# Softplus with two sums on TensorE, one GpSimd multiply per state, and rings of three

## The edit

Softplus before was (max(delta, 0) + e), then (w - 1) minus that, then log(w) minus that, with e = exp(-|delta|) and w = 1 + e: three instructions of VectorE. After, the weights of delta are halved, so that the bank holds delta/2; TensorE adds |delta|/2 to it (that gives max(delta, 0)) and then a rounding term, (w + 1) + e with w = -1 - e, by matmuls with the identity; VectorE makes that term and adds log(1 + e) at the end, two instructions. On ScalarE the log and w move to between the decays of tiles 2 to 5. On GpSimd the two multiplies of three tiles become one of six. The buffers dbu and h get three places instead of two. The last softplus tiles of a chunk come one step later.

```diff
-DELTA_AT = {2 * k: k for k in range(KT)}
+DELTA_AT = {0: 0, 2: 1, 4: 2, 7: 3, 9: 4, 11: 5}
+H_RING, DBU_RING = 3, 3
...
             def state(g):
-                for half in range(2):
-                    ks = slice(half * HALF, (half + 1) * HALF)
-                    pool.wait_ge(du_ready, KT * c + (half + 1) * HALF)
-                    wait(pool, scanned, KT * (g - 2) + (half + 1) * HALF)
-                    pool.tensor_tensor(dbu[:, g % 2, ks, :], du[:, c % 2, ks, :], b, ALU.mult).then_inc(dBu_ready, 1)
+                pool.wait_ge(du_ready, KT * (c + 1))
+                wait(pool, scanned, KT * (g - DBU_RING + 1))
+                pool.tensor_tensor(dbu[:, g % DBU_RING, :, :], du[:, c % 2, :, :], b, ALU.mult).then_inc(dBu_ready, 1)
...
+            def minus_one_plus_exp(m, i):
+                act.wait_ge(exp_neg_done, KT * m + i + 1)
+                act.activation(ww[:, i % 2, :], ee[:, i % 2, :], ACT.Copy, bias=-1.0, scale=-1.0).then_inc(one_plus_exp, 1)
             def log_of_sum(m, i):
-                act.wait_ge(one_plus_exp, item + 1)
-                wait(act, dt_ready, item - 1)
-                act.activation(ll[:, i % 2, :], ww[:, i % 2, :], ACT.Ln).then_inc(ln_done, 1)
+                act.wait_ge(exp_neg_done, KT * m + i + 1)
+                act.activation(ll[:, i % 2, :], ee[:, i % 2, :], ACT.Ln, bias=one).then_inc(ln_done, 1)
...
                         scale_block(g - 1, k - 2)
+                    if k == 2 and (made := piece(g, LOG_AT)):
+                        log_of_sum(*made)
+                    if k == 3 and (made := piece(g, LOG_AT)):
+                        minus_one_plus_exp(*made)
...
                 if made := piece(g, ABS_EXP_AT):
                     abs_of_delta(*made)
-                if made := piece(g, LOG_AT):
-                    add_one(*made)
                 if is_state(g + 1):
                     decay(g + 1, 1)
                 if made := piece(g, ABS_EXP_AT):
                     exp_of_abs(*made)
-                if made := piece(g, LOG_AT):
-                    log_of_sum(*made)
...
+            dve.tensor_scalar(wdl[:, :], wdl[:, :], 0.5, None, ALU.mult)
...
-                dve.scalar_tensor_tensor(delta, delta, 0.0, ee[:, i % 2, :], ALU.max, ALU.add).then_inc(softplus_head, 1)
...
-                dve.scalar_tensor_tensor(delta, ww[:, i % 2, :], -1.0, delta, ALU.add, ALU.subtract).then_inc(softplus_rest, 1)
+            def keep_rounding(m, i):
+                dve.wait_ge(one_plus_exp, KT * m + i + 1)
+                dve.scalar_tensor_tensor(cr[:, i % 2, :], ww[:, i % 2, :], 1.0, ee[:, i % 2, :], ALU.add, ALU.add) \
+                    .then_inc(rounding_kept, 1)
             def finish_softplus(m, i):
-                dve.wait_ge(softplus_rest, item + 1)
+                dve.wait_ge(softplus_added, 2 * (item + 1))
-                dve.tensor_tensor(dt[:, m % 2, i, :], ll[:, i % 2, :], delta_bank(m, i)[:, :], ALU.subtract) \
-                    .then_inc(dt_ready, 1)
+                dve.tensor_tensor(dt[:, m % 2, i, :], delta_bank(m, i)[:, :], ll[:, i % 2, :], ALU.add).then_inc(dt_ready, 1)
             def scan(g, k):
-                dve.wait_ge(dBu_ready, 2 * g + k // HALF + 1)
+                dve.wait_ge(dBu_ready, g + 1)
                 if k == 0:
-                    wait(dve, h_turned, TB * (g - 1))
-                    wait(dve, carry_kept, g - 1)
+                    wait(dve, h_turned, TB * (g - H_RING + 1))
+                    wait(dve, carry_kept, g - H_RING + 1)
...
             for g in STEPS:
+                for k in range(KT):
+                    if is_state(g):
+                        scan(g, k)
+                    if k == 3 and (made := piece(g, FINISH_AT)):
+                        finish_softplus(*made)
+                if made := piece(g, LOG_AT):
+                    keep_rounding(*made)
...
+            def add_to_delta(m, i, made, part):
+                pe.wait_ge(made, KT * m + i + 1)
+                pe.matmul(delta_bank(m, i)[:, :], ident, part[:, i % 2, :], start=False, stop=True, skip_group_check=True) \
+                    .then_inc(softplus_added, 1)
...
                     turn_h(g - 1, 1)
+                if made := piece(g, FINISH_AT):
+                    add_to_delta(*made, rounding_kept, cr)
...
                     add_block(g - 1, 0)
+                if made := piece(g, LOG_AT):
+                    add_to_delta(*made, abs_done, ab)
+                if is_state(g - 1):
                     turn_h(g - 1, 3)
```

More of the change, by code:

```diff
@@ L57 @@
 KT = 4 * D // 128
-HALF = KT // 2
 PAIRS = KT // 2
@@ L214, in vmamba_then_s6 @@
         assert at_taps + 2 * 9 * 128 <= ARENA
[L220 to L223, removed]
+        (dt, du, dbu, h, sc, uu, bb, ab, ee, ww, ll, cr, xd, ys) = lay(0, [
+            2 * KT * T, 2 * KT * T, DBU_RING * KT * T, H_RING * KT * T, SC_RING * UC, 2 * 4 * T, 4 * T,
+            2 * T, 2 * T, 2 * T, 2 * T, 2 * T, T, PAIRS * T])
+        dt, du = (v.rearrange("p (q k t) -> p q k t", q=2, k=KT) for v in (dt, du))
+        dbu = dbu.rearrange("p (q k t) -> p q k t", q=DBU_RING, k=KT)
+        h = h.rearrange("p (q k t) -> p q k t", q=H_RING, k=KT)
         bb = bb.rearrange("p (q i t) -> p q i t", q=2, i=2)
         sc = sc.rearrange("p (q c) -> p q c", q=SC_RING)
-        ee, ww, ll = (v.rearrange("p (q t) -> p q t", q=2) for v in (ee, ww, ll))
+        ab, ee, ww, ll, cr = (v.rearrange("p (q t) -> p q t", q=2) for v in (ab, ee, ww, ll, cr))
         uu = uu.rearrange("p (q j t) -> p q j t", q=2, j=4)
@@ L338, in vmamba_then_s6 @@
         ln_done = sem("ln_done")
-        softplus_head = sem("softplus_head")
-        softplus_rest = sem("softplus_rest")
+        rounding_kept = sem("rounding_kept")
+        softplus_added = sem("softplus_added")
         dt_ready = sem("dt_ready")
@@ L595, in spread_b @@
                 sp.wait_ge(B_stored, 16 * (c + 1))
-                wait(sp, dBu_ready, 4 * (pair - 1))
+                wait(sp, dBu_ready, 2 * (pair - 1))
                 sp.dma_start(bb[:, pair % 2, :, :], bc_d[c % 2, p * 2:p * 2 + 2, :].unsqueeze(0).broadcast_to([128, 2, T])) \
@@ L692, in times_u @@
                 pool.wait_ge(dt_ready, KT * m + i + 1)
-                wait(pool, dBu_ready, 2 * N * (m - 1))
+                wait(pool, dBu_ready, N * (m - 1))
                 pool.tensor_tensor(du[:, m % 2, i, :], dt[:, m % 2, i, :], u_of(m, i), ALU.mult).then_inc(du_ready, 1)
@@ L698, in keep_carry @@
                 pool.wait_ge(scanned, KT * (g + 1))
-                pool.tensor_copy(carry[:, g % N, :], h[:, g % 2, :, T - 1]).then_inc(carry_kept, 1)
+                pool.tensor_copy(carry[:, g % N, :], h[:, g % H_RING, :, T - 1]).then_inc(carry_kept, 1)
             def state(g):
@@ L706, in state @@
                     pool.wait_ge(B_spread[pair % 2], 16 * (pair // 2 + 1))
-                b = bb[:, pair % 2, n % 2, :].unsqueeze(1).broadcast_to([128, HALF, T])
-                for half in range(2):
-                    ks = slice(half * HALF, (half + 1) * HALF)
-                    pool.wait_ge(du_ready, KT * c + (half + 1) * HALF)
-                    wait(pool, scanned, KT * (g - 2) + (half + 1) * HALF)
-                    pool.tensor_tensor(dbu[:, g % 2, ks, :], du[:, c % 2, ks, :], b, ALU.mult).then_inc(dBu_ready, 1)
+                b = bb[:, pair % 2, n % 2, :].unsqueeze(1).broadcast_to([128, KT, T])
+                pool.wait_ge(du_ready, KT * (c + 1))
+                wait(pool, scanned, KT * (g - DBU_RING + 1))
+                pool.tensor_tensor(dbu[:, g % DBU_RING, :, :], du[:, c % 2, :, :], b, ALU.mult).then_inc(dBu_ready, 1)
             for step in STEPS:
@@ L873, in abs_of_delta @@
             def abs_of_delta(m, i):
[L874 to L877, removed]
+                act.wait_ge(delta_psum, KT * m + i + 1)
+                act.activation(ab[:, i % 2, :], delta_bank(m, i)[:, :], ACT.Abs).then_inc(abs_done, 1)
             def exp_of_abs(m, i):
                 act.wait_ge(abs_done, KT * m + i + 1)
[L881 to L887, removed]
+                act.activation(ee[:, i % 2, :], ab[:, i % 2, :], ACT.Exp, scale=-2.0).then_inc(exp_neg_done, 1)
+            def minus_one_plus_exp(m, i):
+                act.wait_ge(exp_neg_done, KT * m + i + 1)
+                act.activation(ww[:, i % 2, :], ee[:, i % 2, :], ACT.Copy, bias=-1.0, scale=-1.0).then_inc(one_plus_exp, 1)
             def log_of_sum(m, i):
-                item = KT * m + i
-                act.wait_ge(one_plus_exp, item + 1)
-                wait(act, dt_ready, item - 1)
-                act.activation(ll[:, i % 2, :], ww[:, i % 2, :], ACT.Ln).then_inc(ln_done, 1)
+                act.wait_ge(exp_neg_done, KT * m + i + 1)
+                act.activation(ll[:, i % 2, :], ee[:, i % 2, :], ACT.Ln, bias=one).then_inc(ln_done, 1)
             def decay(g, k):
@@ L1134, in _ @@
             dve.wait_ge(carry_zeroed, 1)
-            def head_of_softplus(m, i):
-                dve.wait_ge(exp_neg_done, KT * m + i + 1)
```

(22 more changed lines are left out.)

## What the kernel has to compute

```python
dt_r, Bm, Cm = split(xl @ W_x)
delta = jax.nn.softplus(dt_r @ W_delta + b_delta)
def step(h, inps):
    u_t, dt, B_t, C_t = inps
    dA = jnp.exp(dt[:, :, None] * A)
    h = dA * h + (dt * u_t)[:, :, None] * B_t[:, None, :]
    y = jnp.einsum('bdn,bn->bd', h, C_t) + Dv * u_t
    return (h, y)
```

## Where the time went without the edit

| what | value |
|---|---|
| median of three runs | 3219.88 us |
| the profiled execution, its own time | 3222.12 us |
| its span (slowest core, core 3) | 3220.3 us |
| PE busy | 2255.1 us (70%) |
| VectorE (DVE) busy | 2799.7 us (87%) |
| ScalarE (ACT) busy | 2373.6 us (74%) |
| GpSimd (POOL) busy | 2394.9 us (74%) |
| granted TensorE clock, mean of core 3 | 0.855 |

### One profiled run, no edit

The page is one execution under the profiler, slowest core; times in us unless marked ns, Lnnn a source line. Parts: engine busy times, 40 slices in busy tenths (PEclk is TensorE's granted clock), DMA queues, the critical chain, the costliest instruction groups (busy, mean ns, idle before and its releaser), DMA issues. The chain is left out here.

```text
span 3220.3 us, 41810 instructions; the slowest of 8 cores (3167.8 to 3220.3 us)
## 1 busy us (share of the span) xinstructions
PE 2255.1 (70%) x12536; PEld 1672.5 (52%) x12536; DVE 2799.7 (87%) x2608; ACT 2373.6 (74%) x3849; POOL 2394.9 (74%) x1158
## 2 busy tenths in 40 slices
PE   4966666766766767676676676776766699873269
PEld 1535555555555556565555565665555422331159
DVE  3959999999999999999999999999999664699634
ACT  1448888888888888888888888888888533378512
POOL 1329999999999999999999999998999554311340
PEclk6978999989999998989999989899989755685579
DMA  4140111111101111111122121110111593346430
GB/s 135 66 139 34 44 44 43 53 44 43 54 33 54 52 35 54 43 43 54 33 54 53 33 60 37 46 58 29 48 43 34 132 209 88 99 170 218 170 87 13
DMA packets 89471, 223.99 MB, mean 70 GB/s; under 512 B 14324, under 2 KB 20190, under 8 KB 88319
## 3 DMA queue, kind: packets, MB, share of 16 engines
q1 hardware_dynamic: 85024, 208.34, 21.7%
q0 software_dynamic: 4224, 12.98, 1.4%
HBM read 144.56 MB, written 76.71 MB: 69 GB/s over the span
## 5 line engine op out<-in xcount | busy, mean ns | idle before, releaser
L1170 DVE TENSOR_TENSOR_SCAN arena<-bank,carry,arena 128x512 f32<-128x512 f32 x1728 | 2071.1, 1261 | 34.8 <-ACT bank L899 34.4
L713 POOL TENSOR_TENSOR arena<-arena 128x1536 f32<-128x1536 f32 x576 | 1974.9, 3452 | 0.0
L1452 PE MATMUL bank<-cst,arena 128*128 128x128 f32 x10368 | 1444.3, 296 | 681.0 <-DVE arena L1170 444.1
L1452 PEld LDWEIGHTS bank<-cst,arena 128*128 128x128 f32 x10368 | 1270.7, 154 | 929.3 <-DVE arena L1170 758.9
L899 ACT ACTIVATE bank<-arena,aneg 128x512 f32<-128x512 f32 x1728 | 1195.2, 692 | 268.9 <-DVE arena L1170 265.2
L909 ACT ACTIVATE arena<-bank,cct 128x384 f32<-128x384 f32 x1152 | 650.7, 565 | 13.8 <-issue 7.4
L699 POOL COPY carry<-arena 128x6 f32<-128x6 f32 x288 | 55.5, 193 | 165.4 <-DVE arena L1170 164.1
L694 POOL TENSOR_TENSOR arena<-arena 128x512 f32<-128x512 f32 x108 | 137.6, 1274 | 46.7 <-DVE arena L1158 46.7
L1265 DVE TENSOR_TENSOR_SCAN arena<-arena 128x768 f32<-128x768 f32 x88 | 155.1, 1805 | 7.4 <-ACT arena L998 3.3
L1544 PE MATMUL bank<-arena 96*128 96x384 f32 x288 | 130.5, 616 | 33.5 <-DVE arena L1248 31.6
L1578 PE MATMUL bank<-y,w 128*128 128x384 f32 x576 | 113.5, 347 | 37.8 <-issue 37.8
(11 more groups left out here) (132 smaller groups left out, 1850.6 us busy)
## 6 DMA issues: line engine op xcount, KB each, us to landing
arena<-bc_d SPq DMA_DIRECT2D x144, 512.0 KB, 4.2
h_d<-arena SPq DMA_DIRECT2D x96, 384.0 KB, 2.4
arena<-u_d SPq DMA_DIRECT2D x54, 256.0 KB, 3.9
arena<-u_d SPq DMA_DIRECT2D x54, 128.0 KB, 4.1
z_d<-arena SPq DMA_DIRECT2D x18, 256.0 KB, 2.1
u_d<-arena SPq DMA_DIRECT2D x4, 1152.0 KB, 6.2
yf_d<-arena SPq DMA_DIRECT2D x18, 256.0 KB, 3.9
yb_d<-arena SPq DMA_DIRECT2D x18, 256.0 KB, 3.9
```

The source lines that it names most:

```text
L713: pool.tensor_tensor(dbu[:, g % 2, ks, :], du[:, c % 2, ks, :], b, ALU.mult).then_inc(dBu_ready, 1)
L1170: dve.tensor_tensor_scan(h[:, g % 2, k, :], DA[k % 2][:, :], dbu[:, g % 2, k, :], carry[:, n, k:k + 1], ALU.mult, ALU.add).then_inc(scanne ...
L1452: return pe.matmul(to, of, ident, start=first, stop=True, is_transpose=True, skip_group_check=True)
```

## Measured

The kernel now needs 2.1% more time.

The changed kernel takes 3288.63 us (median, 3284.64 to 3291.65) against 3220.76 us for the kernel before in the same comparison: ratio 1.0212, with a 95% interval of 1.0199 to 1.0225. It is 68 us slower, where 3208 us had been forecast.

A forecast was written before the change was run, and what follows sets the result against it. VectorE was taken to set the scan stage's pace, GpSimd close behind. Terms of -0.6 us per chunk, times 18, gave -11 us; +3 us for the first state made 3212, leaned to 3208 us; range 3140 to 3240.

The forecast's parts named there:

- the sum: Per chunk: -3.5 - 3.7 + 5.35 + 0.3 + 0.9 = -0.6 us, times 18 = -11 us.
- VectorE's saved instruction: Scan stage: one of three VectorE instructions per tile goes, 0.58 us each; six per chunk give 3.5 us.
- ScalarE's stalls of the scans: Scan stage, softplus steps: scans stalled by ScalarE's moved log and (-1 - exp), together 5.35 us per chunk.
- VectorE's remaining softplus instructions cost 0.58 us each: Scan stage: VectorE keeps two of three instructions per tile; the removed one started 0.58 us ahead of its follower.
- TensorE's added products find idle time: Scan stage: TensorE's adds to the delta bank, 1.4 us per tile, fit into its idle time.
- The way to slower that the prediction named: TensorE's adds delay turns: each softplus step stalls 0.4 us more, GpSimd late twice a chunk; 3.3 us per chunk, about 3265 us.
- The first scan starts 3 us later: Ahead of the scan stage: the first state starts later, adding 3 us once.
- ScalarE's log and (-1 - exp) between the decays: Tiles 2 to 5: slack 0.35 to 0.4 us, two instructions of about 0.53 us; stalls 0.65 us, about 2.1 when copying y.
- One multiply of six tiles: GpSimd: 6.75 us, no gain in throughput; after a chunk's last times_u about 0.9 us late per chunk.
- VectorE's old waits: Scan stage: VectorE's two waits, 12.6 and 10.2 us per 800, vanish: 3.7 us per chunk.
- the third places of the buffers: Rings of three for dbu and h bring nothing, since the carry orders the multiplies.

## Review

### Why the prediction was wrong

The changed kernel takes 3288.6 us, 2.1% more than before (interval 1.99% to 2.25%), where 3208 us and a range up to 3240 had been given, and slower a chance of 0.20. The main cause: the new order makes VectorE, GpSimd and TensorE wait for one another in three places that the sum had at nearly nothing. Undone together (one operand of VectorE's new instruction in PSUM, one |delta| product per chunk a step later, the first chunk's delta products early) they brought the kernel back to 3226.8 us, a ratio of 1.0025 to the time before. VectorE's saved instruction (0.58 us, 108 times, some 63 us) is real, but ScalarE's stalls of the scans ate it, as forecast.

- *VectorE's remaining softplus instructions cost 0.58 us each.* This failed. The new one, which makes the rounding term, reads two operands from SBUF and takes 908 ns in the mean, 1033 in the median, because it waits for the end of GpSimd's running instruction (in this kernel always the 1.28 us dt*u) and then holds up GpSimd's next one (the mutual wait of the points below). With one of its operands read from PSUM instead, in a run that leaves the rounding term's value out, it took 669 ns, and the scan stage was 26.2 us shorter. The three old instructions each had an operand in PSUM and never showed this. The Trainium skill, page "SBUF — State Buffer", section "SBUF: two separate sides", says that a VectorE operation with two SBUF inputs and a GpSimd operation that reads SBUF shut each other out for a whole instruction. The traces agree: the rounding term ended 0.55 us behind GpSimd's instruction both when that was a 1.28 us one and, with the log moved to the end of the step, when it was a 6.68 us one.
- *TensorE's added products find idle time.* This failed once a chunk. In the step that copies y TensorE has waited 1.77 us for a copy, and the |delta| product stands ahead of the last turn of h, just when the granted clock has fallen to 0.60 of 2.4 GHz. ScalarE waits 1.80 us for the turned block and the next scan comes late, by 1.67 us in the median of all chunks. With that one product a step later, the stage was 22.9 us shorter; the clock fell there too, so its share is not shown. The products are also larger than the 1.4 us a tile of the sum: 91.6 us for 37 tiles between 1000 and 1800 us, 2.5 us a tile. The way to slower that the prediction named, TensorE's products delaying the turns, was this; it was expected in every softplus step, at 0.4 us, and happened in one of six.
- *The first scan starts 3 us later.* It starts 25.7 us later. Only the six-tile multiply was counted, and with two multiplies again, on top of the three edits, the first scan came only 0.5 us sooner; the softplus chain of the first chunk was not looked at. Each of its six tiles takes 7.0 us instead of 2.8, since the next tile's delta product is queued behind the rounding term's. With that product ahead of it the first scan came 17.5 us sooner; what the other 8 us are is not shown.
- *ScalarE's log and (-1 - exp) between the decays stall the scans 0.65 us in five steps, and about 2.1 us in the copying step.* The mechanism held: 0.49 us, and 1.05 + 0.81 + 0.30 = 2.16 us. This is not where the forecast missed, and the end of the step was no better place: with both there, and the mutual wait out of the way, the stage was 11 us longer, not shorter, since the waits moved to the rounding term. The |delta| product still stood in the copying step in that run; the two edits together were not run.
- *One multiply of six tiles takes 6.75 us, brings nothing, and is late 0.9 us a chunk.* 6.71 us and 0.84 us are right in size, but the price of the single multiply was put too low. In the changed kernel two multiplies changed nothing (3288.1 us), because they lengthened the mutual wait by 16.6 us; with the three losses undone they brought 25 us of the stage, where 0.9 us a chunk makes 16.
- *The sum*, -0.6 us a chunk or -11 us for the stage, where 38.7 us more were measured: 50 us apart. VectorE's record in the stage divides them: 27 us of the mutual wait; 23 of the copying step, less 14 because a plain step stalled 0.49 and not 0.65 us; 9 because the scans stand further apart (3 to 5 of them came back with two multiplies, the rest is not explained); 5 because VectorE's old waits, which did go, were 57.8 us and not 63. Ahead of the first scan it is 25.7 us instead of 3. What the third places of the buffers (put at nothing) and the new steps of a chunk's last tiles do by themselves was not run.

### What to carry to other kernels

An instruction is priced by the place of its operands and by what its neighbour runs at that moment: before a VectorE operation from PSUM is traded for one with both inputs in SBUF, look in the timeline at what GpSimd runs there and how much of it is left at that moment: beside the 1.28 us dt*u the instruction took 1.03 us, in the midst of a 6.68 us multiply 4.48 us. Products that TensorE can take "in idle time" are harmless only if none stands ahead of an item that another engine waits for; look at the worst step of a period (here the one that copies y), not at the mean. A reordering made for the steady state must be followed through the filling of the pipeline too: 25.7 of the 68 us lay ahead of the first scan.

### What the runs showed of the hardware

- VectorE with two SBUF operands waits for the end of GpSimd's running instruction: 0.67 us became 4.48 us behind a 6.68 us multiply, and in the run with the log at the end the longest was 7.21 us. GpSimd waits as well: a copy of 128x6 took 0.67 us instead of 0.19.
- The scans, which read one operand from PSUM and one from SBUF, kept 1262 ns beside the 6.71 us multiplies (1261 ns beside the 3.45 us ones).
- TensorE's granted clock went from 1.00 (1056 to 1060 us) to 0.60 (1061 to 1065 us), right after it had idled 1.77 us for a copy and had been busy 1.28 of 4 us; 1.2 GHz, the lower of its two levels, held for most of that stretch.
- ScalarE's log with a bias read from SBUF took 715 ns, the log before the change, without it, 616 ns, for the same 128x512.
